# A convolution's first four channels started during the last evacuation, and the last mixing's low weights made in sixteen pieces

## The chip, the cores and the metric

The kernel runs on one core of a Trainium2 chip. The metric is the device time of one execution in microseconds (us). The core's engines run side by side, each through its own list of instructions in order: TensorE (PE, matrix products; PEld is its loading of weights), VectorE (DVE), ScalarE (ACT), GpSimd (POOL) and SyncE (SP, which here only issues transfers). They meet at semaphores. Transfers run on the core's 16 DMA engines.

## The reference

Four layers with residuals, on `x` of 32 batches, 64 channels and 1024 positions:

```python
x = x + einsum('bct,bcd->bdt', x, W0[condition])          # 64x64 mixing per batch
x = x + lora_mlp(x, W_gate, W_up, W_down, ...)            # down(silu(gate) * up), with low-rank terms per batch
K = s4d_kernel(log_dt, C, log_A_real, A_imag, 1024)       # one kernel of 1024 taps per channel
y = irfft(rfft(x, 2048) * rfft(K, 2048))[..., :1024] + x * D[:, None]
x = x + y * mask                                          # causal convolution, positions beyond length masked
x = x + einsum('bct,bcd->bdt', x, W3[subject]) + b3       # the last mixing, 64x64 per batch
```

## The kernel before

The work is in stages: the first mixing; two passes of 16 batches (512 columns) through the gated layer, each ending with a down projection; the convolution; the last mixing. Matrices go through PE as a high and a low float32r part, so a product of two of them is three matmuls; ACT makes the high part (a copy), and DVE the low one (a subtraction).

**Down projection** (`down_loads`, `down_step`, `down_hi`, `down_lo`, `evac`). It has 78 steps (`DOWN`, 0 to 77) in eight segments, each of which sums into four banks. For step s, SP loads 512 KB into one of four `draw` buffers once `d_lo` of step s-4 is done (`load_down`); a step in `DIFFS`, such as 42 to 51 and 66 to 75, takes another 256 KB into `ysub`, which DVE subtracts first. ACT makes the high part in one of three `dhl` buffers, after PE is done with step s-3; DVE makes the low part; PE runs 12 matmuls of 512 columns. DVE's order is written out: the difference for step s+1 stands ahead of the low part of step s, and other work hangs after chosen steps (`evacuations` and the table in `pass_`). Steps 64 and 76 are tails (20 matmuls of 512 columns in all), 65 and 77 `adapt` steps, whose rows POOL gathers (`load_adapt`) with two indirect transfers once `d_lo` of step 61 or 73 is done. In the second pass, evacuations e7 (after steps 60, 61) and e8 (after 67, 68) write parts of x1, the convolution's input, into `x1s`; e9, the last block, follows step 77. `EV_DOWN * NP` of `d_ev` means that all are done.

x1 of the first pass lies in HBM and is read back in two loads of 2 MB each, `x1s[:, 1]` after step 50's load and `x1s[:, 0]` after step 77's. Meanwhile the taps are computed; `kernel_rows` (after step 63) writes them to `ksb`, POOL stores them, and SP reads each channel back as a 128 x 1024 Toeplitz piece `rtoep` (512 KB; a ring of four). POOL also gathers the last mixing's weights in 16 indirect transfers (`rows_of`, into `wbd3`) and adds the identity to them in one instruction.

**Convolution.** For each of 64 channels: POOL gathers `ug` from `x1s`, ACT makes `toep_h`, `toep` and the high part of `u_hl`, DVE the low parts `toep_l` and of `u_hl`, and PE sums eight blocks (d = 0 to 7, the distance in blocks of 128 positions): the two nearest as three float32r products each, the six far ones as float32 products, which the trace shows as two matmuls each. DVE masks the sum (`yv`) and adds it to `x1s`. After the last channel POOL makes `w3lo`, the low part of the last mixing's weights, in one instruction.

## Time and profile before

| what | us |
|---|---|
| median of 3 runs | 1714.29 (1710.01 to 1715.80) |
| the profiled execution | 1718.79 |
| its span, first to last instruction | 1717.1 |
| PE busy | 1656.9 |
| DVE busy | 1266.4 |
| ACT busy | 709.3 |
| POOL busy | 460.5 |
| mean granted TensorE clock | 0.986 of full |

PE is busy for 96% of the span, so what stands to be won are its idle stretches and the stretches at the lower of its two clock levels. A row of a timeline begins with the start and the duration in us of an instruction or a run of like ones on one engine, then the engine, the line of the kernel, output and inputs, and in brackets how long the engine stood idle before it and what released it. Line numbers in rows are those of the kernel before.

### The profile page before, as it was taken

The page shows a single profiled execution, that of the slowest core. Times are in us where ns is not written, and L with a number is a line of the kernel's source. Part 1 is how long each engine was busy: PE and PEld are TensorE (multiplying, and loading weights), DVE is VectorE, ACT ScalarE, POOL GpSimd, SP SyncE. Part 2 cuts the span into 40 slices and gives each one's busy share as a digit, 9 for nine tenths or more (in the row PEclk, how much of TensorE's full clock was granted, in tenths as well). Part 3 has the DMA queues.
Part 4 walks back from the last instruction along what each step waited for, and adds up shares of the span by engine and source line. Part 5 has one row for each costly group of instructions (what it writes and reads, how often), then busy time and mean ns, then how long its engine had stood idle before and what let it go on. Part 6 is the DMA issues. An engine that isn't in the chain of part 4 may idle for free.

```text
span 1717.1 us, 27107 instructions
## 1 busy us (share of the span) xinstructions
PE 1656.9 (96%) x8664; PEld 1420.6 (83%) x8664; DVE 1266.4 (74%) x1801; ACT 709.3 (41%) x1075; POOL 460.5 (27%) x525
## 2 busy tenths in 40 slices
PE   6899999999998998999999999999999999989998
PEld 6778888888887877888888888888887787879997
DVE  4877778777874875765777777777758987658887
ACT  4433333333332543433333333333334633346656
POOL 6135654444442010002121222222211100443330
PEclk9999999999999999999999999999999999999999
DMA  8545655554556687775333333333327877667744
GB/s 242 192 149 162 187 177 158 167 158 161 161 162 239 224 280 269 243 268 174 111 119 106 117 119 104 113 119 107 116 94 234 270 245 242 230 244 244 239 167 196
DMA packets 148090, 313.73 MB, mean 183 GB/s; under 512 B 18243, under 2 KB 42979, under 8 KB 146755
## 3 DMA queue, kind: packets, MB, share of 16 engines
q1 hardware_dynamic: 110578, 218.17, 39.2%
q0 software_dynamic: 20176, 63.43, 11.6%
q10 hardware_dynamic: 17280, 31.46, 4.9%
q8 instruction: 27, 0.44, 0.1%
q14 instruction: 29, 0.23, 0.0%
HBM read 249.78 MB, written 69.50 MB: 186 GB/s over the span
## 4 chain that ended last, share of the span: by engine, by line
PE 73%; DVE 11%; DMA 6%; issue 4%; POOL 2%; ACT 2%; SPq 1%; another core or an unknown queue 1%; ACTq 0%; DVEq 0%; POOLq 0%
PE ps L1168 55%; PE ps L1437 5%; PE ps L1206 4%; PE ps L1434 3%; DVE dhl L1915 3%; DMA ysub<-act_dram 2%; DMA draw<-in_bd,row_d 1%; PE ps L1466 1%; POOL wbd L658 1%; PE ps L1247 1%; PE ps L1245 1%; DVE draw L1927 1%; DVE xop L1819 1%; PE ps L1450 1%; ACT dhl L855 1%
## 5 line engine op out<-in xcount | busy, mean ns | idle before, releaser
L1168 PE MATMUL ps<-xop,aop_a 128*128 128x512 f32 x2016 | 474.4, 391 | 0.8 <-DVE aop_a L1842 0.8
L1168 PEld LDWEIGHTS ps<-xop,aop_a 128*128 128x128 f32 x2016 | 373.9, 188 | 75.3 <-issue 1.0
L1168 PE MATMUL ps<-dhl 128*128 128x512 f32 x1680 | 390.4, 393 | 8.5 <-DVE dhl L1915 8.4
L1168 PEld LDWEIGHTS ps<-dhl 128*128 128x128 f32 x1680 | 315.8, 189 | 80.2 <-DVE dhl L1915 14.9
L1168 PE MATMUL ps<-xop,aop_b 128*128 128x512 f32 x1512 | 368.7, 393 | 4.9 <-issue 3.1
L1168 PEld LDWEIGHTS ps<-xop,aop_b 128*128 128x128 f32 x1512 | 280.6, 190 | 60.4 <-issue 5.3
L855 ACT ACTIVATE dhl<-draw 128x1024 fp32r<-128x1024 f32 x156 | 164.6, 1059 | 264.8 <-PE ps L1168 155.1
L1915 DVE TENSOR_TENSOR dhl<-draw,dhl 128x1024 fp32r<-128x1024 f32 x156 | 189.8, 1221 | 78.2 <-ACT dhl L855 76.1
L658 POOL DMA_INDIRECT lb_raw<-in_bgu,row_b x168 | 176.9, 1053 | 76.5 <-issue 38.7
L672 POOL TENSOR_SCALAR row_b<-row_b 128x4 int32<-128x4 int32 x40 | 22.6, 566 | 529.4 <-DVE lb_hl L1859 529.4
L1842 DVE TENSOR_TENSOR aop_b<-raw,aop_b 128x512 fp32r<-128x512 f32 x84 | 61.4, 731 | 81.1 <-ACT aop_b L855 80.9
L855 ACT ACTIVATE aop_a<-asum 128x512 fp32r<-128x512 f32 x84 | 48.6, 625 | 171.0 <-DVE asum L1834 137.4
L1206 PEld LDWEIGHTS ps<-t_hl,lb_hl 128*128 128x128 f32 x672 | 97.6, 190 | 9.9
L1437 PE MATMUL ps<-ug,toep 128*128 128x192 f32 (+5 forms) x768 | 104.0, 286 | 0.0
L1437 PEld LDWEIGHTS ps<-ug,toep 128*128 128x128 f32 x768 | 103.7, 196 | 0.0
L1206 PE MATMUL ps<-t_hl,lb_hl 128*128 128x256 f32 x672 | 100.4, 282 | 0.0
L1884 DVE TENSOR_TENSOR g<-ps,u 128x512 f32<-128x512 f32 x42 | 29.0, 691 | 59.4 <-PE ps L1206 59.4
L1842 DVE TENSOR_TENSOR aop_a<-asum,aop_a 128x512 fp32r<-128x512 f32 x84 | 68.4, 852 | 2.7 <-ACT aop_a L855 2.7
L855 ACT ACTIVATE aop_a<-raw 128x512 fp32r<-128x512 f32 x84 | 52.6, 626 | 42.6 <-PE ps L1168 24.8
L843 POOL COPY ug<-x1s 128x256 f32 x64 | 42.1, 661 | 102.2 <-PE ps L1437 94.9
L968 ACT ACTIVATE g<-ps 128x512 f32<-128x512 f32 x42 | 25.1, 597 | 103.0 <-PE ps L1206 103.0
L1168 PE MATMUL ps<-xop,whl 128*128 128x256 f32 (+1 forms) x360 | 59.6, 326 | 7.6 <-DVE whl L1726 6.1
(240 smaller groups left out, 2307.9 us busy)
## 6 DMA issues: line engine op xcount, KB each, us to landing
raw<-in_wgu SPq DMA_DIRECT2D x168, 256.0 KB
draw<-act_dram SPq DMA_DIRECT2D x140, 256.0 KB
rtoep<-k_dram SPq DMA_DIRECT2D x64, 512.0 KB, 4.4
draw<-ws_dram SPq DMA_DIRECT2D x80, 256.0 KB
draw<-in_wd SPq DMA_DIRECT2D x76, 256.0 KB
ysub<-act_dram SPq DMA_DIRECT2D x60, 256.0 KB
wsum<-in_wds SPq DMA_DIRECT2D x20, 512.0 KB
act_dram<-t ACTq DMA_DIRECT2D x40, 256.0 KB, 2.1
```

Of the source, the lines that this page charges most:

```text
L658: pool.indirect_dma_start(out=dst, out_offset=None, in_=table, in_offset=bass.IndirectOffsetOnAxis(ap=index, axis=0)).then_inc(landed, 16)
L672: pool.tensor_scalar(mine, mine, 1.0, None, ALU.add).then_inc(row_next, 1)
L843: pool.tensor_copy(ug[:, j, :, :].rearrange("p l (c b) -> p l c b", c=NCH), x1h[:, :, :, :, g * URING + j]).then_inc(ug_ready, 1)
L855: return act.activation(dst, src, ACT.Copy)
L968: act.activation(g0[:, :], ps[:, BA, :], ACT.Silu).then_inc(silu_done, 1)
L1168: ins = pe.matmul(bank, wt, r, start=start and k == 0 and n == 0, stop=stop and k == nk - 1 and n == 2, skip_group_check=True)
L1206: ins = pe.matmul(bank[:, half * HT:half * HT + HT], tile[:, hl, 4 * c + 2 * half + g, :], t_hl[:, c, g, half, :], start=False, stop=stop ...
L1434: pe.matmul(y[:, d * B:], tile[:, j, block], u_hl[:, j, part, 0:n], start=d == 0 and m == 0, stop=False)
L1437: ins = pe.matmul(y[:, d * B:], toep[:, j, block], u[:, 0:n], start=False, stop=d == KB - 1)
L1842: tt(aop(i, 1), a_source(i), f32(aop(i, 0)), ALU.subtract).then_inc(a_lo, 1)
L1884: tt(g1[:, :], ps[:, BC, :], u2[:, :], ALU.add).then_inc(ev, 1)
L1915: tt(hl[:, 1, :, :], draw[s % RAW_RING][:, :, :], f32(hl[:, 0, :, :]), ALU.subtract).then_inc(d_lo, 1)
```

## The change

- SP: `x1s[:, 1]` is loaded after step 60's load and not 50's; `x1s[:, 0]` after step 64's and not 77's. The first four `rtoep` pieces are loaded after steps 73, 74, 75 and 76, one each. `ksb`, `dd`, `e_last` and `kzero` lie elsewhere, so that `x1s[:, 0]` is free earlier.
- POOL: step 77's gather stands before the last four of the 16 gathers of weights. The first four channels' `ug` is copied in halves: blocks 0 to 3, all that the far sums read, once e8 is done, and the rest after e9. `w3lo` is made in 16 pieces, one after each four channels.
- ACT and DVE: the four Toeplitz pieces are split between steps 75 and 77 and behind 77 (`toeplitz`, `toep_low`). Channel 0's `u_hl` is made from `x1s`. `w3hi` is made after the first four channels' high parts.
- PE: for the first four channels, blocks 4 to 7 (`FAR` on) are summed before the wait for e9, into banks 0, 1, 4 and 5, then blocks 0 to 3. The other 60 channels are as before.

```diff
-        (ksb,), _ = place(first_x1, [("ksb", [LS, C, LS], F32)])
+
+        (ksb,), _ = place(high, [("ksb", [LS, C, LS], F32)])
...
                     load_down(p, s)
-                    if p and s == 50:
+                    if p and s == 60:
 
                         sp.wait_ge(d_ev, n_evd(1, 4, 1))
                         for i in range(4):
                             sp.wait_ge(x1_stored[i], 16)
                         sp.dma_start(x1s[:, 1, :, :], x1_dram[1]).then_inc(x1_in, 16)
-                if p:
-                    sp.wait_ge(k_stored, 32)
-                    sp.dma_start(x1s[:, 0, :, :], x1_dram[0]).then_inc(x1_in, 16)
+                    if p and s == 64:
+                        sp.wait_ge(kg, KG_UV)
+                        sp.dma_start(x1s[:, 0, :, :], x1_dram[0]).then_inc(x1_in, 16)
+                    if p and s >= ND - 1 - TRING and s < ND - 1:
+                        sp.wait_ge(k_stored, 32)
+                        load_toep(s - (ND - 1 - TRING), s - (ND - 1 - TRING))
 
...
             for n in range(PAIRS):
+                if n == 12:
+                    load_adapt(1, 3)
                 rows_of(wbd3[:, n, :], w3[:, :], row_w[:, PAIRS + n:PAIRS + n + 1], w3_in)
-            load_adapt(1, 3)
             pool.wait_ge(w3_in, 16 * PAIRS)
             w = wbd3[:, :, 0:P]
             pool.tensor_tensor(w, w, ident[:, :].unsqueeze(1).to_broadcast([P, PAIRS, P]),
                                ALU.add).then_inc(w3_ready, 1)
 
             pool.wait_ge(x1_in, 16 * 2)
+            x1h = x1s[:, :, :, :].rearrange("p c l (b h) -> p l c b h", h=C)
+
+            def gather_u(j, h, ls, landed):
+                pool.tensor_copy(ug[:, j, ls, :].rearrange("p l (c b) -> p l c b", c=NCH),
+                                 x1h[:, ls, :, :, h]).then_inc(landed, 1)
+
+
+            pool.wait_ge(d_ev, n_evd(1, 8, 1))
+            for j in range(URING):
+                gather_u(j, j, slice(0, FAR), ug_low)
             pool.wait_ge(d_ev, EV_DOWN * NP)
-            x1h = x1s[:, :, :, :].rearrange("p c l (b h) -> p l c b h", h=C)
-            with pool.Fori(0, C // URING) as g:
+            for j in range(URING):
+                gather_u(j, j, slice(FAR, KB), ug_ready)
+            pool.wait_ge(w3_hi, 1)
+            pool.tensor_tensor(w3lo[:, 0, :], wbd3[:, 0, 0:P], w3hi[:, 0, :].bitcast(F32),
+                               ALU.subtract).then_inc(w3_lo, 1)
+            assert C // URING == PAIRS
+            with pool.Fori(1, C // URING) as g:
                 for j in range(URING):
                     pool.wait_ge(conv_done, g * URING + (j + 1 - URING + CREDIT_CONV))
-                    pool.tensor_copy(ug[:, j, :, :].rearrange("p l (c b) -> p l c b", c=NCH),
-                                     x1h[:, :, :, :, g * URING + j]).then_inc(ug_ready, 1)
-
-            pool.wait_ge(w3_hi, 1)
-            pool.tensor_tensor(w3lo[:, :, :], wbd3[:, :, 0:P], w3hi[:, :, :].bitcast(F32),
-                               ALU.subtract).then_inc(w3_lo, 1)
+                    gather_u(j, g * URING + j, slice(0, KB), ug_ready)
+                pool.tensor_tensor(w3lo[:, g, :], wbd3[:, g, 0:P], w3hi[:, g, :].bitcast(F32),
+                                   ALU.subtract).then_inc(w3_lo, 1)
 
 
         @block.scalar
...
                 act.wait_ge(kg, KG_VE)
                 fn(ve[:, :, :], ve[:, :, :], ACT.Exp)
                 fn(s["th"][:, :], s["adt"][:, :], ACT.Tanh, 0.5)
+
+            def toeplitz(h, j):
+
+                if h is j:
+                    act.wait_ge(d_ev, n_evd(1, 1, 1))
+                    act.wait_ge(toep_in[j], 16)
...
@@ -1116,7 +1144,9 @@
                              24: [lambda: form_hi(1, 5)], 42: [form_last]})
                 else:
                     down(1, {11: [lambda: save_p1(1)], 22: [sine_u], 23: [sine_u_quarter], 24: [sines_of_step],
-                             26: [sine_v], 27: [exp_u], 29: [exp_v]})
+                             26: [sine_v], 27: [exp_u], 29: [exp_v], 75: [lambda: toeplitz(0, 0)],
+                             76: [lambda: toeplitz(1, 1)],
+                             77: [lambda: toeplitz(2, 2), lambda: toeplitz(3, 3)]})
 
             act.wait_ge(ids_in, 16)
...
+                act.activation(u_hl[:, j, 0, :], ug[:, j, :, :].rearrange("p l b -> p (l b)"),
+                               ACT.Copy).then_inc(u_hi, 1)
+
+
+            act.wait_ge(x1_in, 16 * 2)
             act.wait_ge(d_ev, EV_DOWN * NP)
-            with act.Fori(0, C // TRING) as g:
+            x1h = x1s[:, :, :, :].rearrange("p c l (b h) -> p l c b h", h=C)
+            act.activation(u_hl[:, 0, 0, :].rearrange("p (l c b) -> p l c b", l=KB, c=NCH), x1h[:, :, :, :, 0],
+                           ACT.Copy).then_inc(u_hi, 1)
+            for j in range(1, TRING):
+                u_split(j, j)
+            act.wait_ge(w3_ready, 1)
+            act.activation(w3hi[:, :, :], wbd3[:, :, 0:P], ACT.Copy).then_inc(w3_hi, 1)
+            with act.Fori(1, C // TRING) as g:
                 for j in range(TRING):
                     act.wait_ge(toep_in[j], g * 16 + 16)
                     act.wait_ge(conv_done, g * TRING + (j + 1))
-                    act.activation(toep_h[:, j, :], rtoep[:, j, T - 1:T - 1 - TS:-1], ACT.Copy).then_inc(toep_hi, 1)
-                    act.activation(toep[:, j, TS:T], rtoep[:, j, T - 1 - TS::-1], ACT.Copy).then_inc(toep_ready, 1)
-
-                    act.wait_ge(ug_ready, g * TRING + (j + 1))
-                    act.activation(u_hl[:, j, 0, :], ug[:, j, :, :].rearrange("p l b -> p (l b)"),
...
+                    for m, (tile, part) in enumerate(((toep_h, 0), (toep_h, 1), (toep_l, 0))):
+                        pe.matmul(y[:, d * B:], tile[:, j, block], u_hl[:, j, part, 0:n],
+                                  start=start and d == 0 and m == 0, stop=False, skip_group_check=True)
+
+            def blocks(j, bank, ds, start, stop):
+
+                y = ps[:, bank, 0:KB * B]
+                u = ug[:, j, :, :].rearrange("p l b -> p (l b)")
+                for d in ds:
+                    ins = pe.matmul(y[:, d * B:], toep[:, j, d * P:(d + 1) * P], u[:, 0:(KB - d) * B],
+                                    start=start and d == ds[0], stop=stop and d == ds[-1],
+                                    skip_group_check=True)
+                return ins
+
+
+            pe.wait_ge(d_ev, n_evd(1, 8, 1))
+            for j in range(TRING):
+                pe.wait_ge(toep_ready, j + (1 + TRING))
+                pe.wait_ge(ug_low, j + 1)
+                blocks(j, FIRST_Y[j], range(FAR, KB), True, False)
+            for j in range(TRING):
+                pe.wait_ge(toep_lo, j + (1 + TRING))
+                pe.wait_ge(u_lo, j + 1)
+                near(j, FIRST_Y[j], False)
+                pe.wait_ge(ug_ready, j + 1)
+                blocks(j, FIRST_Y[j], range(SPLIT, FAR), False, True).then_inc(conv_done, 1)
+            with pe.Fori(1, C // TRING) as g:
                 for j in range(TRING):
                     h = g * TRING + j
                     pe.wait_ge(toep_ready, h + (1 + TRING))
                     pe.wait_ge(toep_lo, h + (1 + TRING))
                     pe.wait_ge(u_lo, h + 1)
                     pe.wait_ge(y_done, h + (1 + CREDIT_Y - 2))
-                    y = ps[:, j % 2, 0:KB * B]
-                    u = ug[:, j % URING, :, :].rearrange("p l b -> p (l b)")
-                    for d in range(KB):
-                        block, n = slice(d * P, (d + 1) * P), (KB - d) * B
-                        if d < SPLIT:
...
+                    pe.wait_ge(w3_lo, PAIRS)
                 for k in range(2):
                     pe.wait_ge(x2_lo, 2 * n + k + 1)
...
+                   ALU.subtract).then_inc(toep_lo, 1)
 
 
...
                         34: [coefficients_c], 41: [coefficients_d], 45: [v_magnitudes], 48: [u_magnitudes],
                         51: [u_times_c], 55: [u_times_b], 56: [u_times_a], 57: [sum_of_u],
-                        63: [kernel_rows], 76: [mask_of_lengths]})
+                        63: [kernel_rows], 74: [mask_of_lengths], 76: [lambda: toep_low(0, 0)],
+                        77: [lambda: toep_low(1, 1), lambda: toep_low(2, 2), lambda: toep_low(3, 3)]})
 
             pass_(0)
...
-            conv_lo(0, 0)
-            conv_lo(1, 1)
-            with dve.Fori(0, C // TRING - 1) as g:
+
+            dve.wait_ge(u_hi, 1)
+            by_chunk = "p (l c b) -> p l c b"
+            tt(u_hl[:, 0, 1, :].rearrange(by_chunk, l=KB, c=NCH), x1h[:, :, :, :, 0],
+               f32(u_hl[:, 0, 0, :]).rearrange(by_chunk, l=KB, c=NCH), ALU.subtract).then_inc(u_lo, 1)
+            u_low(1, 1)
+            for h in range(TRING):
+                if h + 2 < TRING:
+                    u_low(h + 2, h + 2)
+                else:
+                    conv_lo(h + 2, (h + 2) % TRING)
+                conv_out(h, h, FIRST_Y[h])
```

SP's list of transfers at the end of the second down projection, before; `draw_97` is step 75's buffer, `draw_94` that of the tail 76:

```order
L531 DMA draw_97<-in_wd 128x512
L535 DMA draw_97<-act_dram 128x512
L500 DMA ysub_102<-act_dram 128x512
L523 DMA draw_94<-in_wd 128x512 x2
L550 DMA x1s<-x_dram 128x4096
L623 DMA rtoep<-k_dram 128x1024 x4
```

The same place in the changed kernel:

```order
L449 DMA rtoep<-k_dram 128x1024
L542 DMA draw_97<-in_wd 128x512
L546 DMA draw_97<-act_dram 128x512
L511 DMA ysub_102<-act_dram 128x512
L449 DMA rtoep<-k_dram 128x1024
L534 DMA draw_94<-in_wd 128x512 x2
L449 DMA rtoep<-k_dram 128x1024
```

The 2 MB of `x1s` have left this place, and the pieces of `rtoep` stand between the loads of the last steps. POOL's list from the store of the taps, before; `draw_95` is step 77's buffer:

```order
L824 DMA k_dram<-ksb 32x64x32
L827 IOTA mask 128x256
L658 DMA wbd_148<-in_w,row_w 128x129 x16
L658 DMA draw_95<-in_bd,row_d 128x512 x2
L834 TENSOR_TENSOR wbd_148<-wbd_148,ident 128x16x128
```

The same in the changed kernel, up to the loop over channels:

```order
L830 DMA k_dram<-ksb 32x64x32
L834 IOTA mask 128x256
L664 DMA wbd_148<-in_w,row_w 128x129 x12
L664 DMA draw_95<-in_bd,row_d 128x512 x2
L664 DMA wbd_148<-in_w,row_w 128x129 x4
L842 TENSOR_TENSOR wbd_148<-wbd_148,ident 128x16x128
L849 COPY ug<-x1s 128x128 x8
L860 TENSOR_TENSOR w3lo<-wbd_148,w3hi 128x128
```

The addition of the identity still stands ahead of the first copies of `ug`. PE's list from step 77 on in the changed kernel, where before the first row was followed by the first channel's six near matmuls (256 and 224 columns) and its six far blocks; of each part one channel is shown:

```order
L1391 MATMUL ps<-t_hl,dhl_100 128x256 x16
L1470 MATMUL ps<-ug,toep 128x128
L1470 MATMUL ps<-ug,toep 128x96
L1470 MATMUL ps<-ug,toep 128x64
L1470 MATMUL ps<-ug,toep 128x32
...
L1462 MATMUL ps<-u_hl,toep_h 128x256 x2
L1462 MATMUL ps<-u_hl,toep_l 128x256
L1462 MATMUL ps<-u_hl,toep_h 128x224 x2
L1462 MATMUL ps<-u_hl,toep_l 128x224
L1470 MATMUL ps<-ug,toep 128x192
L1470 MATMUL ps<-ug,toep 128x160
```

The matmuls of the four channels are the same in number; the far ones of all four stand first.

## Rows read from the trace of the kernel before

**Rows 1.** Timeline around the stall of step 50 in the second pass.

```profile
1395.67 38.01 PE L1168 MATMUL ps<-dhl 128*128 128x512 f32 x167
...
1423.35 0.33 SPq L547 DMA_DIRECT2D x1s<-x_dram  x1
...
1434.73 0.69 DVE L1927 TENSOR_TENSOR draw<-draw,ysub 128x512 f32<-128x512 f32 x1 [4.68 <-DMA ysub<-act_dram]
...
1436.61 19.74 PE L1168 MATMUL ps<-dhl 128*128 128x512 f32 x73 [2.92 <-DVE dhl L1915]
```

**Rows 2.** Windows: PE, PEld, DVE, ACT, POOL busy; PEclk, DMA share, GB/s.

```profile
1436.00:1440.00 4.00, 3.39 (x8) 2.72 (x9) 3.96 (x4) 1.51 (x2) 0.00 (x0) 0.50 0.65 201
1440.00:1444.00 4.00, 4.00 (x13) 3.10 (x13) 1.87 (x3) 1.06 (x1) 0.00 (x0) 0.65 0.66 218
```

**Rows 3.** Chain that ended last, at step 50: start, duration, what.

```profile
1436.61 22.92 PE ps L1168 x87
```

**Rows 4.** Windows of the last steps, columns as in rows 2.

```profile
1460.00:1480.00 20.00, 20.00 (x206) 17.25 (x206) 10.93 (x10) 5.31 (x6) 2.14 (x2) 1.00 0.55 186
...
1510.00:1521.00 11.00, 11.00 (x50) 9.10 (x49) 3.12 (x5) 2.27 (x3) 5.19 (x2) 1.00 0.97 367
```

**Rows 5.** Timeline of steps 66 to 77.

```profile
1489.59 27.39 PE L1168 MATMUL ps<-dhl 128*128 128x512 f32 x120
...
1503.23 0.95 POOL L658 DMA_INDIRECT wbd<-in_w,row_w  x1 [0.30 <-issue]
...
1507.53 0.33 SPq L550 DMA_DIRECT2D x1s<-x_dram  x1
...
1508.32 0.69 DVE L1927 TENSOR_TENSOR draw<-draw,ysub 128x512 f32<-128x512 f32 x1 [0.82 <-issue]
1508.74 1.09 POOL L658 DMA_INDIRECT draw<-in_bd,row_d  x1 [0.31 <-issue]
1508.93 2.49 DVE L1915 TENSOR_TENSOR dhl<-draw,dhl 128x1024 fp32r<-128x1024 f32 x2
...
1514.86 4.25 POOL L834 TENSOR_TENSOR wbd<-wbd,ident 128x2048 f32<-128x2048 f32 x1 [3.77 <-DMA wbd<-in_w,row_w]
...
1519.95 1.06 ACT L855 ACTIVATE dhl<-draw 128x1024 fp32r<-128x1024 f32 x1 [6.73 <-DMA draw<-in_bd,row_d]
...
1522.33 2.18 PE L1354 MATMUL ps<-t_hl,dhl 128*128 128x256 f32 x16 [0.81 <-DVE dhl L1915]
```

**Rows 6.** Timeline of PE in the first pass's down projection.

```profile
614.63 35.66 PE L1168 MATMUL ps<-dhl 128*128 128x512 f32 x156 [0.93 <-DVE dhl L1915]
```

**Rows 7.** Timeline from the last evacuation to the first channel.

```profile
1523.66 2.35 DVE L1937 TENSOR_TENSOR x1s<-ps,x0r 128x1024 f32<-128x1024 f32 x2 [1.39 <-PE ps L1354]
...
1526.42 2.71 POOL L843 COPY ug<-x1s 128x256 f32 x4 [7.31 <-DVE x1s L1937]
...
1528.69 0.80 PE L1434 MATMUL ps<-u_hl,toep_h 128*128 128x256 f32 x2 [4.19 <-DVE u_hl L2096]
```

**Rows 8.** Chain that ended last, at the fifth channel.

```profile
1540.55 0.76 PE ps L1434 x6
1541.31 1.42 PE ps L1437 x12
1542.72 0.76 PE ps L1434 x6
```

**Rows 9.** Timeline of the convolution's end.

```profile
1664.18 0.41 DVE L2096 TENSOR_TENSOR u_hl<-ug,u_hl 128x256 fp32r<-128x256 f32 x1
...
1666.01 4.39 POOL L847 TENSOR_TENSOR w3lo<-wbd,w3hi 128x2048 fp32r<-128x2048 f32 x1 [2.57 <-ACT w3hi L1140]
1666.28 4.39 DVE L2096 TENSOR_TENSOR u_hl<-ug,u_hl 128x256 fp32r<-128x256 f32 x1
...
1671.15 0.49 PE L1434 MATMUL ps<-u_hl,toep_h 128*128 128x256 f32 x2 [1.99 <-DVE yv L2103]
...
1672.28 2.85 PE L1437 MATMUL ps<-ug,toep 128*128 128x192 f32 x12
```

More of the change, by code:

```diff
@@ L438, in _, with load_toep @@
         def _(sp):
+            kt = bass.AP(k_dram.tensor, 0, [[KROW, C], [1, P], [1, T]])
+            def load_toep(h, j):
+                sp.dma_start(rtoep[:, j, :], kt[h]).then_inc(toep_in[j], 16)
             def load_x(p, qs):
@@ L618, in _ @@
             pass_(1)
-            kt = bass.AP(k_dram.tensor, 0, [[KROW, C], [1, P], [1, T]])
-            def load_toep(h, j):
-                sp.dma_start(rtoep[:, j, :], kt[h]).then_inc(toep_in[j], 16)
-            sp.wait_ge(k_stored, 32)
-            for j in range(TRING):
-                load_toep(j, j)
             with sp.Fori(1, C // TRING) as g:
@@ L1050, in exp_v @@
                 fn(s["th"][:, :], s["adt"][:, :], ACT.Tanh, 0.5)
+            def toeplitz(h, j):
+                if h is j:
+                    act.wait_ge(d_ev, n_evd(1, 1, 1))
+                    act.wait_ge(toep_in[j], 16)
+                act.activation(toep_h[:, j, :], rtoep[:, j, T - 1:T - 1 - TS:-1], ACT.Copy).then_inc(toep_hi, 1)
+                act.activation(toep[:, j, TS:T], rtoep[:, j, T - 1 - TS::-1], ACT.Copy).then_inc(toep_ready, 1)
             def pass_(p):
@@ L1131, in _ @@
                     act.wait_ge(conv_done, g * TRING + (j + 1))
[L1132 to L1140 removed]
+                    toeplitz(g * TRING + j, j)
+                    u_split(g * TRING + j, j)
             def x2_hi_part(n):
@@ L1417, in _, with near @@
             pass_(1)
-            pe.wait_ge(d_ev, EV_DOWN * NP)
-            with pe.Fori(0, C // TRING) as g:
+            def near(j, bank, start):
+                y = ps[:, bank, 0:KB * B]
+                for d in range(SPLIT):
+                    block, n = slice(d * P, (d + 1) * P), (KB - d) * B
+                    for m, (tile, part) in enumerate(((toep_h, 0), (toep_h, 1), (toep_l, 0))):
+                        pe.matmul(y[:, d * B:], tile[:, j, block], u_hl[:, j, part, 0:n],
+                                  start=start and d == 0 and m == 0, stop=False, skip_group_check=True)
+            def blocks(j, bank, ds, start, stop):
+                y = ps[:, bank, 0:KB * B]
+                u = ug[:, j, :, :].rearrange("p l b -> p (l b)")
[16 more added lines that the diff above has]
+            with pe.Fori(1, C // TRING) as g:
                 for j in range(TRING):
@@ L1426, in _ @@
                     pe.wait_ge(y_done, h + (1 + CREDIT_Y - 2))
-                    y = ps[:, j % 2, 0:KB * B]
-                    u = ug[:, j % URING, :, :].rearrange("p l b -> p (l b)")
-                    for d in range(KB):
-                        block, n = slice(d * P, (d + 1) * P), (KB - d) * B
-                        if d < SPLIT:
-                            products_of_block = ((toep_h, 0), (toep_h, 1), (toep_l, 0))
-                            for m, (tile, part) in enumerate(products_of_block):
-                                pe.matmul(y[:, d * B:], tile[:, j, block], u_hl[:, j, part, 0:n],
-                                          start=d == 0 and m == 0, stop=False)
-                        else:
-                            ins = pe.matmul(y[:, d * B:], toep[:, j, block], u[:, 0:n], start=False,
-                                            stop=d == KB - 1)
-                    ins.then_inc(conv_done, 1)
+                    near(j, j % 2, True)
+                    blocks(j, j % 2, range(SPLIT, KB), False, True).then_inc(conv_done, 1)
             pe.wait_ge(x2_done, C + CREDIT_Y)
```

42 lines of the change are left out of this document (24 added, 18 removed).

## The prediction

> **What bounds the kernel now.** I read the page's busy shares first: PE is busy 96% of the span, so a gain has to come from a stretch where it idles or runs at its lower clock. I then read PE's timeline and chain from step 50 of the second pass to the last mixing, which is where the change acts, then the windows for clock and transfers, and last what DVE, ACT and POOL did in front of each idle stretch. Three stalls stand there.
>
> The first is at step 50. PE runs its 512-column matmuls at 38.01/167 = 0.2276 us each, stops, and starts again at 1436.61 after 2.92 us [rows 1]. DVE had waited 4.68 us for `ysub`, issued behind the 2 MB load at 1423.35 [rows 1]. Step 51's difference stands ahead of step 50's low part on DVE, so a late transfer for 51 holds 50. The clock is then at its lower level, 1.2 GHz: granted 0.50 and then 0.65 on average in two windows [rows 2]. The next 87 matmuls take 22.92 us where 87 x 0.2276 is 19.80 [rows 3]. The stall costs 2.92 + 3.12 = 6.0 us.
>
> The second is between step 77 and the convolution. Step 77 ends at 1522.33 + 2.18 = 1524.51 [rows 5]; the evacuation, POOL's copy and the splits follow, and PE idles 4.19 us [rows 7]. The fifth channel starts at 1540.55 [rows 8]. A channel costs 1542.72 - 1540.55 = 2.17 us in the steady stage [rows 8], so four would take 8.7; from step 77's end they took 16.0.
>
> The third is before the last channel. DVE's subtraction for it, 0.41 us one channel before, takes 4.39 beside POOL's 4.39 us for `w3lo` [rows 9]. PE idles 1.99 us and then needs, from 1671.15 to 1672.28 + 2.85, 3.98 us in place of 2.17 [rows 9]. This costs 3.8 us.
>
> **The change, part by part.**
>
> *The two loads of x1.* `x1s[:, 1]` now leaves behind step 60's load, some 27 us later. Steps 61 to 63 load 512 KB and have no difference, where 50 and 51 load 768 KB; the windows around them show transfers at 0.55 of the engines' time [rows 4]. 2 MB at the 367 GB/s of the fullest window [rows 4] are 5.7 us. Even if a load behind it landed as late as `ysub` did, 11.4 us after the 2 MB were issued, the tail 57 and `adapt` step 58, which PE runs just before, are long and give it that time. `x1s[:, 0]` follows four steps later, ahead of the loads of 66 and 67; these are used only after PE's run on the taps, behind step 61. I take the old stall as gone, 6.0 us, and the new places as free. Bounds: from 0 to 6.0 gained, if the same stall opens at the new place, and a further 6.0 lost if the second load makes one of its own.
>
> *The four `rtoep` loads and step 77's gather.* The DMA engines are full here, and the data of the last steps come just in time: DVE waited 0.82 us for step 75's at 1508.32 [rows 5]. Each `rtoep` is 512 KB, 1.4 us at 367 GB/s. Two stand ahead of step 75's data, +2.9 us; four of POOL's gathers of weights (64 KB each, the 13th at 1503.23 [rows 5]) are no longer ahead of it, about -0.9. So the difference for 75 comes 2 us later. It holds the low part of step 74, now begun at 1508.93, ended at about 1510.2 [rows 5], then at 1512.2. PE wants step 74 at 1489.59 + 8 x 12 x 0.2282 = 1511.5 (27.39/120 = 0.2282 [rows 5]). Stall: 0.8 us, with bounds 0 and 4 x 1.4 = 5.7. A stop that short does not bring the lower clock: after one of 0.93 us, 156 matmuls took 35.66, or 0.2286 each [rows 6]. On the other side stands a gain: the gather at 1508.74 landed only at 1519.95 with 4 MB of `x1s` and `rtoep` issued from 1507.53 on, and PE idled 0.81 us for it [rows 5]. With 2 MB fewer in this stretch (5.7 us of transfer) it lands by 1516.5, ACT and DVE need some 2.3 us (1.06 + 2.49/2), and PE is free only at 1522.3. The gather itself is not issued earlier: POOL reaches it at 1503.23 but must wait for step 73's low part, for which SP also waited until 1507.53. The two cancel: 0.
>
> *POOL.* The last four gathers of weights move behind step 77's and are issued from 1511 to 1516.5; before, the last had landed at the start of the addition, 1514.86 [rows 5]. I take 1519.5 to 1520.5, so that the 4.25 us addition ends at 1524 to 1525, just as PE ends step 77. Copies of half the size, 2.71/4/2 = 0.34 us each [rows 7], then feed PE. Bounds: the addition ends between 1519 (as before) and 1528.
>
> *PE.* Far sums begin at about 1525.0 and cover the last evacuation (2.35 us [rows 7]) and channel 0's split; two thirds of 1.42 us for each channel [rows 8] is 3.8 in all. The near sums wait about 0.7 us more and the rest of the handover costs 0.6. From 1524.5 on: 0.5 + 8.7 + 0.7 + 0.6 = 10.5 us in place of 16.0, so 5.5 gained, with bounds of 0 (POOL late) and 7.3 (8.7 us alone). The clock stays at 2.4 GHz, since no idle stretch is as long as the 1.99 or 2.92 that it fell after. ACT's early `w3hi` (one copy of 128 x 2048) ends before the fifth channel needs ACT. The 16 pieces of `w3lo` are 4.39/16 = 0.3 us each, beside a PE-bound stage in which DVE waits on PE for part of each channel.
>
> *The end.* Without the long `w3lo`, the 3.8 us go. The masking and adding of the last channel stay.
>
> Sum: 6.0 + 0 + 5.5 + 3.8 = 15.3 us. The profiled execution took 1718.79 us, 1717.1 of span and 1.7 around it, which gives 1703.5. The median of the runs shown lies 4.5 lower, at 1714.29, so the forecast is 1699.0.
>
> *A rule against it.* In rows 9 a DVE subtraction of two SBUF operands stood still for the whole of POOL's instruction. The Trainium skill, SBUF — State Buffer, section "SBUF: two separate sides", says that GpSimd and a DVE operation with two SBUF inputs share a port pair as an exclusive lock: whichever starts first keeps it for its whole instruction. The trace agrees, 4.39 us against 0.41. By that rule POOL's addition, now later, could hold step 77's low part; what that would cost is rival 2.
>
> **The rivals.**
>
> 1. *The far sums come late.* If the weights land after 1523, POOL's addition ends after 1527 and the first copies come when e9 is done anyway. PE then idles as before, the clock falls, and the 5.5 us are not gained: 1704.5. For it: the addition still stands ahead of the copies, and a gather took 11 us to land at 1508.74 [rows 5]. Against: 2 MB fewer are queued there.
>
> 2. *POOL's addition takes the place of the stall.* If it starts just before step 77's low part, at 1518 to 1519.5, that part ends 4.25 us later and its own 1.23 after that, at up to 1525, and PE idles 2.7 us before step 77 and then runs at the lower clock for 3.0 more: 1699.0 + 5.7 = 1704.7. It decides when the weights land before step 77's high part is made. Against: the weights are issued behind the gather and should land later.
>
> 3. *The stall moves.* The 2 MB at step 60 or 64 delay a later step as they did step 50: 6.0 us not gained, 1705.0. For: the load is the same. Against: rows 4's 0.55, and no differences in steps 61 to 63.
>
> 4. *The transfers starve the last steps: slower.* If 2 + 2 MB within four steps and 2 MB of `rtoep` within the next ten cannot be carried beside the steps' own data, the stall at 50 only moves (0 gained), the second load makes another (-6.0), the four `rtoep` add 5.7 and the clock's 3.0, and late pieces also leave the far sums nothing to run early. With 3.8 from the end: 1714.3 + 14.7 - 3.8 = 1725.2. It decides where PE waits at two places for `dhl` by more than 2 us each. For: the last steps are at the limit already [rows 4, 5]. Against: the mean over steps 60 to 66 is 186 GB/s.
>
> **How the numbers follow.** Forecast 0.62 (its own range 1695 to 1703), rival 1 0.17, rival 2 0.08, rival 3 0.08, rival 4 0.03, and 0.02 for several of the first three at once, near 1710. A measurement of this kernel can tell about 0.3%, 5.1 us, from no change. Faster by more: all of the forecast and of rivals 1 to 3 less their upper ends, 0.93; within: 0.04; slower: 0.03. The range reaches down to 1694, the larger bound at the convolution's start and runs that lie as low as 1710 did, and up to 1707, past rivals 1 to 3.
>
> **What would show it.** Right: no idle PE at step 50 and a granted clock of 1.00 from there to the mixing; no PE wait over 1 us from step 60 to 77; the float32 matmuls of `toep` starting within 1 us of step 77's end and before DVE's last evacuation; the fifth channel some 10.5 us after step 77; no DVE subtraction of 4 us at the end. Wrong: a wait of DVE for `ysub` or `draw` at 61 to 76 with PE idle behind it, a `dhl` subtraction of over 4 us beside POOL's addition, or PE idle over 2 us until a POOL copy. A median above 1709 would mean that two of the three gains are not there.

## The result: faster by half of what was forecast

The changed kernel took 1706.03 us (median of 7 runs, 1703.60 to 1707.85), the kernel before 1714.29 beside it (7 runs, 1710.01 to 1716.87). The ratio is 0.9956, 95% interval 0.9945 to 0.9968: a gain of 8.3 us where 15.3 were forecast. The time lies in the range on record, 1694 to 1707, but not in the forecast's own, 1695 to 1703; at 1706 it stands 1 to 2 us above the times of rivals 1 to 3, and none of them is what the profiled execution shows.

The three stalls of the kernel before are gone. PE's timeline of the changed kernel (start, duration, what, count, and in brackets the idle time before and who ended it):

```profile
1380.21 68.58 PE L1205 MATMUL ps<-dhl 128*128 128x512 f32 x300 [0.80 <-DVE dhl L1976]
...
1502.28 5.74 PE L1205 MATMUL ps<-dhl 128*128 128x512 f32 x24 [0.58 <-DVE dhl L1976]
...
1512.39 2.07 PE L1391 MATMUL ps<-t_hl,dhl 128*128 128x256 f32 x16
...
1514.86 3.73 PE L1470 MATMUL ps<-ug,toep 128*128 128x128 f32 x32 [0.40 <-DVE x1s L1998]
1518.42 0.48 PE L1462 MATMUL ps<-u_hl,toep_h 128*128 128x256 f32 x2
...
1524.55 0.47 PE L1462 MATMUL ps<-u_hl,toep_h 128*128 128x256 f32 x2 [0.74 <-ACT toep L1078]
```

The first row runs through the place of the stall at step 50 [rows 1]: 300 matmuls at 0.2286 us without a stop. The second is step 74's, the third step 77's, now without the idle time in front of it that [rows 5] shows. The fourth are the far sums, 0.40 us behind step 77's end at 1514.46, where PE stood 4.19 us in [rows 7]. (The row names DVE's evacuation as what ended the 0.40 us; in the code PE waits there for e8 and for POOL's first copies of `ug`, which began at 1514.33.) The last is the fifth channel, 10.09 us after step 77's end; before it was 16.0.

The granted clock in the windows that answer to [rows 2, 4] (PE, PEld, DVE, ACT, POOL busy; PEclk, DMA share, GB/s):

```profile
1436.00:1440.00 4.00, 4.00 (x19) 3.32 (x18) 3.28 (x4) 1.41 (x2) 1.14 (x2) 1.00 0.41 136
1440.00:1444.00 4.00, 4.00 (x19) 3.32 (x18) 4.00 (x4) 1.61 (x2) 1.15 (x1) 1.00 0.79 250
1460.00:1480.00 20.00, 20.00 (x206) 17.29 (x205) 10.79 (x12) 5.48 (x6) 7.19 (x7) 1.00 0.84 306
1510.00:1521.00 11.00, 10.60 (x81) 10.00 (x79) 4.89 (x7) 4.64 (x7) 8.21 (x11) 1.00 0.42 132
```

It is 1.00 at step 50 and through the handover. The transfers have moved as meant: 0.55 of the engines' time became 0.84 between 1460 and 1480, and 0.97 became 0.42 after 1510.

What was lost stands behind the fifth channel. There the kernel before took 1717.1 - 1540.55 = 176.55 us to the end of its span, with the 3.8 us stall inside; the changed one took 1704.3 - 1524.55 = 179.75. So some 7 us are spent in the loop over channels, which the prediction had put at no cost. Windows of the loop, of the kernel before:

```profile
1560.00:1580.00 20.00, 20.00 (x167) 20.00 (x167) 16.40 (x37) 13.31 (x28) 5.96 (x10) 1.00 0.72 239
1600.00:1620.00 20.00, 20.00 (x167) 20.00 (x166) 16.67 (x37) 13.34 (x28) 6.09 (x10) 1.00 0.74 238
```

and of the changed one:

```profile
1560.00:1580.00 20.00, 19.66 (x159) 19.46 (x158) 18.81 (x36) 12.37 (x26) 9.28 (x11) 1.00 0.65 226
1600.00:1620.00 20.00, 19.53 (x156) 19.29 (x156) 18.82 (x35) 12.05 (x26) 9.34 (x11) 1.00 0.69 225
```

PE's clock is the same and its busy share hardly differs; the counts tell it: 156 to 159 matmuls in 20 us in place of 167. DVE is busy 18.8 us of 20 with fewer instructions (35 or 36 in place of 37). The groups of instructions of the stretch 1560 to 1640 (busy, mean ns) show which ones became longer, of before:

```profile
L843 POOL COPY ug<-x1s 128x256 f32 x37 | 24.2, 655 | 56.4 <-PE ps L1437 56.4
L2093 DVE TENSOR_TENSOR toep_l<-rtoep,toep_h 128x256 fp32r<-128x256 f32 x37 | 15.2, 412 | 0.0
```

and of the changed kernel:

```profile
L849 POOL COPY ug<-x1s 128x256 f32 x35 | 33.2, 947 | 42.5 <-PE ps L1470 42.5
L1774 DVE TENSOR_TENSOR toep_l<-rtoep,toep_h 128x256 fp32r<-128x256 f32 x35 | 26.9, 769 | 0.0
```

The same subtraction takes 0.77 us in place of 0.41, the same copy 0.95 in place of 0.66. The timeline of DVE and POOL tells why. Before, one channel:

```profile
1562.47 0.42 DVE L2103 TENSOR_TENSOR yv<-ps,mask 128x256 f32<-128x256 f32 x1 [0.23 <-PE ps L1437]
1563.03 0.73 DVE L2107 TENSOR_TENSOR x1s<-x1s,yv 128x256 f32 x1
1563.68 0.41 DVE L2093 TENSOR_TENSOR toep_l<-rtoep,toep_h 128x256 fp32r<-128x256 f32 x1
...
1562.50 0.66 POOL L843 COPY ug<-x1s 128x256 f32 x1 [1.52 <-PE ps L1437]
```

DVE waits 0.23 us for PE's last matmul of the channel; that matmul lets `yv` and POOL's copy start together, at 1562.47 and 1562.50. `yv` takes one operand from PSUM and its usual 0.42 us. In the changed kernel:

```profile
1565.11 0.41 DVE L2165 TENSOR_TENSOR yv<-ps,mask 128x256 f32<-128x256 f32 x1
1565.65 0.75 DVE L2169 TENSOR_TENSOR x1s<-x1s,yv 128x256 f32 x1
1566.31 0.77 DVE L1774 TENSOR_TENSOR toep_l<-rtoep,toep_h 128x256 fp32r<-128x256 f32 x1
...
1565.91 0.89 POOL L849 COPY ug<-x1s 128x256 f32 x1 [1.35 <-PE ps L1470]
```

DVE does not wait for PE any more: it is late. PE's last matmul releases the copy when DVE is already in the addition to `x1s`. The copy, 0.89 us long here, ends 0.49 us into `toep_l`'s subtraction, and the subtraction takes 0.36 us longer. So DVE needs 2.25 us a channel (the next `toep_l` starts at 1568.56), and 2.52 where one of POOL's pieces stands in it (from 1561.55 to 1564.07); in the kernel before it needs 2.17 - 0.23 = 1.94. PE needs 2.17, which lies between the two. So whoever is ahead stays ahead: a DVE that waits for PE stays below 2.17, and one that is late stays above it. The new start hands DVE the first four channels faster than it takes them: PE begins their near sums 1.28 us apart, from 1518.42 to 1522.25, and DVE's four `yv` stand 1.99 us apart, from 1519.99 to 1525.95. So DVE enters the loop late, and the 0.74 us of PE before the fifth channel are the first sign of it: the row names ACT's `toep`, which is the seventh channel's, but in the code PE waits there for the third channel's `yv`, which ended at 1524.40. I call the one order in step and the other out of step.

### The profile page after: what moved, and what is told of

Same layout as the page of the kernel before. It is cut to its first block, busy times and chain, and to the rows that moved or that the text cites. A ratio compares the mean times of both kernels' runs of the same rounds, so it can differ in the third digit from the quotient of the medians.

```text
span 1704.3 us, 27121 instructions
## 1 busy us (share of the span) xinstructions
PE 1654.8 (97%) x8664; PEld 1418.3 (83%) x8664; DVE 1283.6 (75%) x1801; ACT 709.4 (42%) x1075; POOL 481.9 (28%) x544
## 4 chain that ended last, share of the span: by engine, by line
PE 73%; DVE 14%; DMA 6%; issue 4%; ACT 1%; POOL 1%; SPq 1%; DVEq 0%; ACTq 0%; POOLq 0%
PE ps L1205 59%; PE ps L1243 5%; DMA ysub<-act_dram 3%; DVE dhl L1976 3%; DVE toep_l L1774 2%; PE ps L1218 2%; PE ps L1522 1%; DVE u_hl L2154 1%; PE ps L1470 1%; PE ps L1284 1%; PE ps L1282 1%; DVE draw L1988 1%; DVE yv L2165 1%; DMA draw<-in_bd,row_d 1%; PE ps L1506 1%
## 5 line engine op out<-in xcount | busy, mean ns | idle before, releaser
L1205 PEld LDWEIGHTS ps<-dhl 128*128 128x128 f32 x1680 | 314.0, 188 | 77.3 <-DVE dhl L1976 12.8
L1470 PE MATMUL ps<-ug,toep 128*128 128x128 f32 (+5 forms) x768 | 101.5, 282 | 0.4 <-DVE x1s L1998 0.4
L849 POOL COPY ug<-x1s 128x256 f32 (+1 forms) x68 | 58.9, 871 | 70.2 <-PE ps L1470 69.9
L875 ACT ACTIVATE aop_b<-raw 128x512 fp32r<-128x512 f32 x84 | 52.7, 628 | 33.1 <-PE ps L1205 31.3
```

Source lines behind the costliest of these rows:

```text
L849: pool.tensor_copy(ug[:, j, ls, :].rearrange("p l (c b) -> p l c b", c=NCH), x1h[:, ls, :, :, h]).then_inc(landed, 1)
L875: return act.activation(dst, src, ACT.Copy)
L1205: ins = pe.matmul(bank, wt, r, start=start and k == 0 and n == 0, stop=stop and k == nk - 1 and n == 2, skip_group_check=True)
L1470: ins = pe.matmul(y[:, d * B:], toep[:, j, d * P:(d + 1) * P], u[:, 0:(KB - d) * B], start=start and d == ds[0], stop=stop and d == ds[-1] ...
```

## The experiments

Each time is a median with the ratio to runs of the kernel before on the same chip. The first four kernels of this section stood on one chip, where the kernel before took 1712.56 us; the next four (up to the late DVE) on a second, at 1713.29; the last two, and the second run of the held copy, on a third, at 1710.73.

**The low weights in one instruction again** (in the changed kernel; it asks whether the sixteen pieces slow the loop).

```diff
-            pool.wait_ge(w3_hi, 1)
-            pool.tensor_tensor(w3lo[:, 0, :], wbd3[:, 0, 0:P], w3hi[:, 0, :].bitcast(F32),
-                               ALU.subtract).then_inc(w3_lo, 1)
...
-                pool.tensor_tensor(w3lo[:, g, :], wbd3[:, g, 0:P], w3hi[:, g, :].bitcast(F32),
-                                   ALU.subtract).then_inc(w3_lo, 1)
+
+            pool.wait_ge(w3_hi, 1)
+            pool.tensor_tensor(w3lo[:, :, :], wbd3[:, :, 0:P], w3hi[:, :, :].bitcast(F32),
+                               ALU.subtract).then_inc(w3_lo, 1)
```

The lines added stand behind the loop over channels.

> The changed kernel with w3lo made again in one instruction behind the last gather, everything else as changed. Theory P (the sixteen pieces are what slows the convolution: each holds DVE's subtractions, and without them DVE falls back under PE's 2.17 us a channel): the loop runs at 2.17, 7 us come back, and the stall before the last channel costs 3.8 again: about 1703. Theory S (DVE comes late out of the first four channels, from then on each copy of ug stands in front of toep_l's subtraction, and this keeps itself up at 2.25 us a channel without any pieces): toep_l's subtraction stays at 0.78 us, only the pieces' own share of some 3 us comes back, the stall costs 3.8: about 1706.5.

Measured 1706.86 us, 0.9962 (0.9944 to 0.9980). In the loop:

```profile
1560.00:1580.00 20.00, 20.00 (x162) 19.94 (x162) 18.82 (x36) 12.79 (x27) 8.19 (x9) 1.00 0.69 232
...
L1773 DVE TENSOR_TENSOR toep_l<-rtoep,toep_h 128x256 fp32r<-128x256 f32 x36 | 28.1, 781 | 0.0
```

With no piece in the loop `toep_l` still takes 0.78 us and DVE is as busy. The pieces are not the cause: without them the loop makes 162 matmuls in 20 us, with them 156 to 159. They lengthen a loop that is already bound by DVE, and what they cost there is about what they give at the end, where the stall before the last channel is back:

```profile
1663.29 0.47 PE L1461 MATMUL ps<-u_hl,toep_h 128*128 128x256 f32 x2 [3.88 <-DVE yv L2164]
```

The same profile shows rival 1 at work in one execution, the slowest of this kernel's seven. PE waited 2.45 us for the first copies, and the far sums then took 6.90 us in place of 3.73:

```profile
1517.23 6.90 PE L1469 MATMUL ps<-ug,toep 128*128 128x128 f32 x32 [2.45 <-POOL ug L849]
```

**The pieces alone** (in the kernel before: `w3lo` in sixteen pieces, `w3hi` ahead of the loop, nothing else).

```diff
-            with pool.Fori(0, C // URING) as g:
...
+            pool.wait_ge(w3_hi, 1)
+            pool.tensor_tensor(w3lo[:, 0, :], wbd3[:, 0, 0:P], w3hi[:, 0, :].bitcast(F32),
+                               ALU.subtract).then_inc(w3_lo, 1)
+            assert C // URING == PAIRS
+            with pool.Fori(1, C // URING) as g:
...
+                pool.tensor_tensor(w3lo[:, g, :], wbd3[:, g, 0:P], w3hi[:, g, :].bitcast(F32),
+                                   ALU.subtract).then_inc(w3_lo, 1)
```

> The kernel before with only w3lo in sixteen pieces (and w3hi behind the first four channels). Theory P: the pieces alone bring the loop to about 2.29 us a channel, +7, and take 3.8 at the end: about 1717.5, no faster than before. Theory S: the loop starts in step as before, toep_l's subtraction stays at 0.41 us and the loop at 2.17, and the 3.8 us are a gain: about 1710.5.

Measured 1709.16 us, 0.9981 (0.9967 to 0.9994): 3.4 us gained, near the 3.8 of the stall. The loop keeps its 167 matmuls beside the pieces:

```profile
1600.00:1620.00 20.00, 20.00 (x167) 20.00 (x166) 17.08 (x37) 13.16 (x28) 8.19 (x13) 1.00 0.74 239
```

So the prediction's price of the pieces, nothing, holds for a loop that is in step.

**x1's second half at step 60 alone** (in the kernel before).

```diff
-                    if p and s == 50:
+                    if p and s == 60:
```

> The kernel before with one edit: x1s[:, 1] is loaded behind step 60's load and not 50's. Theory A1 (the stall at step 50 is in every execution): no idle PE at step 50 and 6.0 us less, 1708.3. Theory A2 (the profiled execution of before, 4.5 us over the median of its runs, had a longer stall than most): 2 to 3 us less, about 1711.5. Under both the new place costs nothing.

Measured 1708.39 us, 0.9970 (0.9956 to 0.9985): 4.2 us gained, where 6.0 were forecast: between the two theories. The stall at step 50 is gone, and no other took its place: PE's wait in front of step 77 is 1.43 us in its profile where [rows 5] has 0.81.

**The kernel before once more**, without an edit.

> The kernel before once more, for a second profile. Under A1 PE stands still for some 2.9 us at step 50 again and runs at the lower clock behind it; under A2 the stall is shorter than 2 us or gone. The stall between step 77 and the first channel (4.2 us) and the one before the last channel (2.0 us) are there under both.

It was run once, in 1713.44 us. Its profile has a span of 1712.0 us and all three stalls; the first two in its timeline of PE:

```profile
1431.55 20.94 PE L1168 MATMUL ps<-dhl 128*128 128x512 f32 x84 [3.28 <-DVE dhl L1915]
...
1521.90 0.80 PE L1434 MATMUL ps<-u_hl,toep_h 128*128 128x256 f32 x2 [4.19 <-DVE u_hl L2096]
```

The stall at step 50 is there, 3.28 us, but the 84 matmuls behind it take 20.94 us; at the 0.2286 us of a matmul above they would take 19.2. So it costs 3.28 + 1.7 = 5.0 us here, against 6.0 in the profile that the prediction read. The kernel with the pieces alone, which has this stall too, shows that the same idle time can cost still less:

```profile
1428.23 20.68 PE L1180 MATMUL ps<-dhl 128*128 128x512 f32 x84 [2.92 <-DVE dhl L1927]
```

Behind the same 2.92 us as in [rows 1] the lower clock cost 20.68 - 19.2 = 1.5 us here and 3.1 there. So a stall's price in one profile is not its price in the median.

**One wait ahead of the loop** (in the changed kernel): TensorE waits for DVE once.

```diff
+            pe.wait_ge(x2_done, TRING + CREDIT_Y)
             with pe.Fori(1, C // TRING) as g:
```

> The changed kernel with one wait more: TensorE starts the convolution's loop (5th channel) only when VectorE has added the fourth channel to x1s. Out-of-step theory: the loop is slow only because VectorE enters it late, so that POOL's copy of the next channel starts behind VectorE's addition and stands beside its subtraction for toep_l; one wait lets VectorE get ahead once, and the loop then runs as in the kernel before: toep_l 0.41 us, 167 matmuls in 20 us, 2.17 us a channel; the wait costs 1 to 2.5 us once, the loop gives back about 7: 1699 to 1702. Layout theory (toep_h, toep_l and u_hl lie in another order now, and the copies are slower for that): toep_l stays at 0.78 and the loop at 2.25 to 2.29; with the wait's price 1707 to 1709. If POOL's sixteen pieces throw VectorE back each time: back to 2.25 after the first piece, 1706 to 1708.

Measured 1704.42 us, 0.9949 (0.9929 to 0.9969), above the 1699 to 1702 expected. The wait and a loop window:

```profile
1527.15 0.48 PE L1462 MATMUL ps<-u_hl,toep_h 128*128 128x256 f32 x2 [3.78 <-DVE toep_l L1775]
...
1520.00:1530.00 10.00, 6.22 (x40) 6.01 (x39) 7.16 (x14) 5.16 (x11) 4.07 (x6) 0.88 0.47 141
...
1600.00:1620.00 20.00, 20.00 (x168) 20.00 (x167) 17.09 (x39) 13.16 (x28) 7.48 (x12) 1.00 0.68 236
```

One wait of 3.78 us brings the whole loop back to 168 matmuls in 20 us, with the tiles where the change put them and with the pieces in place. That refutes the layout theory and the pieces that throw DVE back. But the wait was expected at 1 to 2.5 us; it took 3.78, and the clock fell behind it (0.88 over that window; the fifth channel's twelve matmuls of 192 columns and fewer took 2.92 us where they take 1.58 a channel later). So it pays back nearly all that it gains.

**POOL's copy held until DVE comes to `yv`** (in the changed kernel).

```diff
                     pool.wait_ge(conv_done, g * URING + (j + 1 - URING + CREDIT_CONV))
+                    pool.wait_ge(u_lo, g * URING + (j - 1))
                     gather_u(j, g * URING + j, slice(0, KB), ug_ready)
```

> The changed kernel with one wait more on POOL: in the loop its copy of u for channel h+4 starts only when VectorE has written the low half of u for channel h+2, that is when VectorE comes to yv of channel h, as it did in the kernel before. Out-of-step theory: the copy then stands beside yv and not beside toep_l's subtraction however late VectorE is, toep_l is back at 0.41 us, VectorE needs about 1.7 us a channel and catches up within a few channels: 2.17 us a channel, no price for TensorE, 1698 to 1701. Layout theory: nothing changes, 1704 to 1708. The copy may come too late for ScalarE's split of u, two channels on: then TensorE waits for u's low half and the time is above 1706.

Measured 1701.27 us, 0.9925 (0.9903 to 0.9948), and 1698.19 us, 0.9929 (0.9908 to 0.9949), when it was run again. The expectation of that second run:

> The kernel copy_in_step once more (the changed kernel, with POOL's copy in the loop held until VectorE comes to yv), beside the next two for their differences: 1700 to 1702 (1701.3 the first time). The gain on the kernel before should then be the sum of the three parts: 4.2 to 5.3 us for x1's read at step 60, 5 to 6 for the start of the convolution, 3.4 to 3.8 for the end, 12.6 to 15.1 in all.

The two were measured on different chips; the ratios agree. The first lies just above the 1698 to 1701 expected, the second below its 1700 to 1702. Rows of the second run:

```profile
1509.91 2.08 PE L1392 MATMUL ps<-t_hl,dhl 128*128 128x256 f32 x16
...
1521.27 0.47 PE L1463 MATMUL ps<-u_hl,toep_h 128*128 128x256 f32 x2 [0.54 <-DVE yv L2166]
...
1600.00:1620.00 20.00, 20.00 (x167) 20.00 (x167) 17.04 (x37) 13.35 (x28) 8.25 (x13) 1.00 0.74 240
...
L849 POOL COPY ug<-x1s 128x256 f32 x37 | 24.1, 651 | 50.1 <-PE ps L1471 50.1
L1775 DVE TENSOR_TENSOR toep_l<-rtoep,toep_h 128x256 fp32r<-128x256 f32 x37 | 16.6, 449 | 0.0
```

DVE is late at the fifth channel here too (PE waits 0.54 us for it), but the copy can't get in front of `toep_l`, and DVE catches up. From the fifth channel to the end of the span it takes 1694.2 - 1521.27 = 172.93 us: 6.8 less than the changed kernel, and the kernel before without its 3.8 us stall, 172.75, within 0.2. This is the fastest version found, some 5 us below the changed kernel by the ratios (0.9927 against 0.9956). Its gain, 12.5 us (12.0 in the first measurement), falls just short of the 12.6 to 15.1 expected for the three parts.

**x1's second half back at step 50** (in the changed kernel: the first edit undone).

> The changed kernel with x1's second half read back at step 50 again, as in the kernel before; all else stays. If the stall at step 50 is worth in the median what one profile showed (2.9 us of waiting and 3.1 us at the lower clock): 1711 to 1713. If it is worth what that one edit gave alone on the kernel before (4.2 us): 1709 to 1711. If the last steps' other loads take it up: no change, 1706.

Measured 1711.35 us, 0.9984 (0.9970 to 0.9997): against the changed kernel's 0.9956 it costs 0.28%, 4.8 us. Its profile has the stall at its old place, 4.00 us long:

```profile
1436.73 22.19 PE L1205 MATMUL ps<-dhl 128*128 128x512 f32 x84 [4.00 <-DVE dhl L1976]
```

So the edit is worth 4 to 5 us, from both sides, and nothing took it up.

**DVE made late once, in the kernel before.** Four products that nobody reads, ahead of its loop; the loop is untouched.

```diff
             conv_lo(1, 1)
+            dve.wait_ge(conv_done, 1 + CREDIT_CONV)
+            for n in range(4):
+                tt(yv[:, 0, :, :], mask[:, :, :], mask[:, :, :], ALU.mult).then_inc(late, 1)
+                dve.wait_ge(late, n + 1)
             with dve.Fori(0, C // TRING - 1) as g:
```

> The kernel before, all of it, with VectorE made late once: ahead of the convolution's loop it waits for the first channel and then makes four products more, of mask by mask into a buffer that is not read (some 2 to 3 us in all), and nothing in the loop is touched. Out-of-step theory: the loop of the kernel before falls into the slow order too and stays there for the 60 channels: toep_l near 0.78 us, 158 to 162 matmuls in 20 us, 2.25 us a channel, +2 to 3 us once and +5 us over the loop: 1719 to 1723. Layout theory, or a loop that recovers by itself: the price of the delay alone, 1714 to 1717, toep_l back at 0.41 after a few channels.

Measured 1720.04 us, 1.0039 (1.0023 to 1.0054), inside the out-of-step theory's numbers. The delay is 2.13 us at 1528.79; more than 100 us later the loop is still out of step:

```profile
1640.00:1660.00 20.00, 20.00 (x162) 19.98 (x162) 18.87 (x36) 12.70 (x27) 8.09 (x9) 1.00 0.70 233
...
1561.33 0.77 DVE L2108 TENSOR_TENSOR x1s<-x1s,yv 128x256 f32 x1
1562.02 0.78 DVE L2094 TENSOR_TENSOR toep_l<-rtoep,toep_h 128x256 fp32r<-128x256 f32 x1
...
1561.60 0.91 POOL L844 COPY ug<-x1s 128x256 f32 x1 [1.35 <-PE ps L1438]
```

The same picture as in the changed kernel, in a program that has none of its edits. A delay of 2 us costs 6.7, because the loop does not recover from it in any stretch looked at.

**Far sums not ahead of the last evacuation** (in the kernel with the copy held; PE waits for the evacuation of the last block too).

```diff
-            pe.wait_ge(d_ev, n_evd(1, 8, 1))
+            pe.wait_ge(d_ev, EV_DOWN * NP)
```

> copy_in_step with one wait changed: TensorE's far blocks of the first four channels wait until the last block of x1 is evacuated too, so that nothing covers that evacuation. If the covered evacuation is what the new start gives: TensorE stands idle some 4 us behind step 77 as in the kernel before, with a lower clock behind it, and the time is 4 to 6 us above copy_in_step's. If the gain lay in making the Toeplitz tiles and the splits early: 1 to 2 us above it, since the far sums themselves only change their place.

Measured 1700.93 us, 0.9937 (0.9914 to 0.9959), against 0.9929 for the copy held alone: 2.7 us more by the medians, 1.4 by the ratios, with intervals that overlap.

```profile
1510.60 2.07 PE L1392 MATMUL ps<-t_hl,dhl 128*128 128x256 f32 x16
1514.23 3.76 PE L1471 MATMUL ps<-ug,toep 128*128 128x128 f32 x32 [1.56 <-DVE x1s L1999]
...
1523.63 0.47 PE L1463 MATMUL ps<-u_hl,toep_h 128*128 128x256 f32 x2 [0.42 <-DVE yv L2166]
```

PE waits 1.56 us, not 4, and from step 77's end (1512.67) to the fifth channel it takes 10.96 us, against 9.28 with the evacuation covered (step 77 ended at 1509.91 + 2.08 = 1511.99 in the second run above; the first run's profile gives 9.26). So the cover is worth 1.7 us in the profiles, which fits the theory that expected 1 to 2; the times alone don't tell it from the other. By subtraction, the other 5 of the 6.8 us between 16.04 and 9.28 come from what was made ready ahead: Toeplitz tiles, copies of `ug` and splits that no longer stand between the evacuation and PE's first matmul. No run takes these apart.

**The low weights in one instruction, with the loop in step** (in the kernel with the copy held; the first edit of this section).

> copy_in_step with the last mixing's low weights made in one instruction behind the loop, as in the kernel before. If the sixteen pieces cost nothing in a loop that is in step: the stall of about 4 us before the last channel is back and the time is 3.4 to 5 us above copy_in_step's, with 167 matmuls in 20 us in both. If the pieces cost the loop 0.1 us each: 2 to 3 us above it.

Measured 1700.80 us, 0.9940 (0.9918 to 0.9963), against 0.9929: 2.6 us more by the medians, 1.9 by the ratios, with intervals that overlap. By that alone it fits the theory of pieces that cost 0.1 us each. The stall is back, 2.01 us in this profile, with the lower clock behind it (0.91 in the window, where 1.00 stood):

```profile
1651.50 0.48 PE L1462 MATMUL ps<-u_hl,toep_h 128*128 128x256 f32 x2 [2.01 <-DVE yv L2165]
...
1640.00:1660.00 20.00, 16.74 (x126) 16.55 (x125) 15.03 (x25) 5.21 (x12) 6.41 (x4) 0.91 0.12 44
```

From the fifth channel to the end its profile takes 1699.6 - 1522.90 = 176.7 us, 3.8 more than with the pieces: the size of the third stall, and the loop makes 167 matmuls from 1600 to 1620 in both profiles. I take the pieces as free in step for that; the runs alone don't tell 3.8 from 2.

## Why the prediction was half right, by its own steps

*The two loads of x1* were taken as worth 6.0 us. The stall went and did not come back elsewhere, so rival 3 did not happen. But 6.0 was one execution's number: moved alone it gave 4.2, undone it cost 4.8.

*The `rtoep` loads and the gather of step 77* were to cancel: a stall of 0.8 us before step 74, and the 0.81 us before step 77 gone. The changed kernel has 0.58 and none. The kernel with the copy held has 1.74 and 1.76 us at step 74, so the term is uncertain by a microsecond, inside its bounds. Two details of its working are weaker than they look: four gathers of 64 KB are 0.7 us at 367 GB/s, not 0.9, and [rows 5] names no transfer as the end of DVE's 0.82 us, which the working put down to step 75's data.

*POOL's addition* was to end just as PE ends step 77. It did: it ran from 1510.18 for 4.20 us, to 1514.38, beside an end at 1514.46. Rival 2 did not happen, since step 77's low part had been made by 1507.9. Rival 1 is real but rare: of the eight profiles with the new start one shows PE waiting 2.45 us for the first copies, and one 0.93.

*The start of the convolution* was to take 10.5 us and took 10.09, a gain of 5.95 for a forecast of 5.5. The number is nearer than the working, and in part by luck. The working named the covered evacuation first, but with the far sums held back only 1.7 us of the gain went; and the 0.7 us of waiting that it gave the near sums did not come, while 0.74 us came before the fifth channel, where DVE was late.

*The end*: the long subtraction is gone, 3.4 us alone in medians for 3.8.

*The step that failed* is the sentence on the sixteen pieces: "beside a PE-bound stage in which DVE waits on PE for part of each channel". It took the loop's bound as a fact of the stage, and cost everything in it at nothing. DVE's wait is there in the kernel before, 0.23 us, but only while POOL's copy starts beside `yv`. The change makes DVE late by handing it four channels faster than it takes them, and nothing in the working followed DVE through those four. The loop then runs at 2.25 us a channel, and at 2.5 where a piece stands in it, and takes about 7 us more: 179.75 - 172.93 = 6.8 in the profiles, some 5 by the ratios. The pieces were mis-sized as well: one takes 0.59 us in the changed kernel's loop, not 0.3.

With what the runs showed for its terms, the sum is 4.2 to 4.8 for the loads of x1, 0, 5.9 for the start, 3.4 for the end, and 5 to 7 lost in the loop: 6.5 to 9.1 us, where 8.3 were measured.

The prediction weighed the lock of the Trainium skill (SBUF — State Buffer, "SBUF: two separate sides": GpSimd and a DVE operation with two SBUF inputs hold a shared port pair for a whole instruction each, whichever starts first) for one long addition only. The traces agree with it in the loop, too, if not to the tenth of a microsecond: the subtraction beside the copy takes 0.77 us in place of 0.41, where a hold to the copy's end would make it 0.49 + 0.41 = 0.90, and `yv`, with one input in PSUM, keeps its 0.42 beside the same copy.

*The profiles' difference* is 1717.1 - 1704.3 = 12.8 us. Of this, 3.9 lie ahead of step 32 (its matmuls begin at 1384.10 before and at 1380.21 after), 6.2 between there and step 77's end, 5.9 between that and the fifth channel, and -3.2 behind it. The first is no work of the change: the two kernels with one wait more, which are the same up to there, reach the same place early in the second pass's down projection at 1290.74 and at 1297.75; and the profiled execution of before, at 1718.79, lay above all 7 timed ones. Without it 8.9 remain, beside 8.3 in the medians.

## What to carry to other kernels

A loop in which one engine's instruction can hold up another's may have two steady rates, one for each order of the two; before a stage's slack is used as cover, work out the cycle of the second engine in both orders and see whether the bound lies between. Then follow the engine with the slack through the new prologue: if it enters late, it may never catch up. A wait that pins the colliding instruction to a harmless place (here on POOL, which has time) cost PE nothing that the profile shows and was worth more than a wait that lets the late engine catch up.

## What the runs showed of the hardware that was not expected

Two steady rates of the same instructions: 167 matmuls in 20 us or 162, chosen by a delay of 2.13 us and kept for more than 100 us. A busy share doesn't show it: PE reads 20.00 of 20 in both, since the ends of matmuls are modelled there, and PEld 20.00 and 19.98; the counts do.

From step 32 of the second pass on, PE's idle stretches sort by length in these profiles: after 0.40 to 1.76 us the granted clock stayed at 1.00 (the 1.76 us stand before step 74 in the held copy's second run, and the 24 matmuls behind them took 5.74 us, as after 0.58), after 1.99 to 4.19 us it fell. The longest of these falls was behind the 2.45 us of rival 1: 0.54, 0.50 and 0.68 from 1517 to 1529 in windows of 4 us, where [rows 2] has 0.50 and 0.65; the lower level, 1.2 GHz, reads 0.50.

The length alone does not decide, though. At about 807 us, PE waits 1.93 us in the changed kernel and 1.94 us in the kernel where TensorE waits once; from 808 to 812 us the granted clock is 0.61 in the first and 1.00 in the second.
